# Wo's sums issued behind head 5, two tiles normalised by ScalarE, operands read from PSUM, last multiplications moved

## The diff under test

GpSimd issues the two first sums of Wo behind head 5's split instead of behind head 7's, the others between other products; the first block of Wo is loaded ahead of mod2; mod4, and the loads behind it, wait for later sums. ScalarE normalises tiles 6 and 7 with a shift computed by GpSimd. silu's rows are made by transposes, and copied to PSUM for gate parts 3 to 7. The gated output is written to PSUM and read there. The multiplications of heads 14 and 15 stand behind `route_weights` of tile 0.

```diff
@@ -55,6 +55,7 @@
 ITEMS = ["mod0", "mod1", "wq0", "wq1", "mod2", "mod3", "mod4", "mod5", "fw0", "fw1", "rb0", "rb1"]
 LB_AT = 3 * HID
 GROWS = (B + 1) * KC
+ACT_LN1 = (6, 7)
 
 
 def build(nc, x_d, c_d, wmod_d, wq_d, bq_d, z_d, wo_d, m_d, fw_d, lb_d, fb_d, map_d, out_d):
@@ -205,11 +206,13 @@
         mask_ready, zcol_ready, bias_set = sem("mask_ready"), sem("zcol_ready"), sem("bias_set")
         mod_done, mrow_ready, modT_done, mods_ready = sem("mod_done"), sem("mrow_ready"), sem("modT_done"), sem("mods_ready")
         srow_done, srow_ready, raw_ready = sem("srow_done"), sem("srow_ready"), sem("raw_ready")
+        psrow_ready = sem("psrow_ready")
         prod_ready, shift_sum = sem("prod_ready"), sem("shift_sum")
         gcol_ready, growT_done, grow_ready = sem("gcol_ready"), sem("growT_done"), sem("grow_ready")
         gate_out, gate_in = ([sem(f"{w}{g}") for g in range(2)] for w in ("gate_out", "gate_in"))
         st_ready, var_ready, rstd_ready, shift_ready = sem("st_ready"), sem("var_ready"), sem("rstd_ready"), sem("shift_ready")
         full_dve = sem("full_dve")
+        hn_act, shift1_ready = sem("hn_act"), sem("shift1_ready")
         hn_ready, t_done, full_ready, hi_ready, lo_ready = sem("hn_ready"), sem("t_done"), sem("full_ready"), sem("hi_ready"), sem("lo_ready")
         piece_in = [sem(f"piece_in{j}") for j in range(KC)]
         piece_done, piece_row_ready, pieceT_done, piece_ready = (
@@ -319,15 +322,15 @@
                 sp.dma_start(x_sb[:, t, :], x_d[t]).then_inc(x_in[t], 16)
             load("wq1")
             sp.dma_start(zin[:, :], z_d).then_inc(z_in, 16)
+            for a in range(2):
+                sp.dma_start(wosum[:, 4 * a:4 * a + 4, :], wo_d[0][:, a]).then_inc(wo_in[0][a], 16)
             load("mod2")
             sp.dma_start(mT[:, :, :], m_d).then_inc(m_in, 16)
             sp.dma_start(mapi[:, :], map_d.broadcast_to([P, NR])).then_inc(map_in, 16)
-            for a in range(2):
-                sp.dma_start(wosum[:, 4 * a:4 * a + 4, :], wo_d[0][:, a]).then_inc(wo_in[0][a], 16)
             load("mod3")
-            sp.wait_ge(wo_in[2][0], 16)
+            sp.wait_ge(wo_in[2][1], 16)
             load("mod4")
-            sp.wait_ge(wo_in[2][1], 16)
+            sp.wait_ge(wo_in[3][0], 16)
             sp.dma_start(fbias[:, :], fb_d.broadcast_to([P, FW])).then_inc(bias_in, 16)
             for name in ("mod5", "fw0", "fw1"):
                 load(name)
@@ -396,6 +399,12 @@
                 pool.tensor_scalar(rs[:, 1, 2, t:t + 1], mv[:, 1, t, 0:1], -1.0, rs[:, 1, 1, t:t + 1], ALU.mult,
                                    ALU.mult).then_inc(shift_ready, 1)
 
+            def shift1(t):
+
+                pool.wait_ge(rstd_ready, min(t // 2 + 1, 3))
+                pool.tensor_scalar(rs[:, 0, 2, t:t + 1], mv[:, 0, t, 0:1], -1.0, rs[:, 0, 1, t:t + 1], ALU.mult,
+                                   ALU.mult).then_inc(shift1_ready, 1)
+
             rstd(0, 0, 0, 2)
             rstd(1, 0, 2, TPB)
 
@@ -456,6 +465,10 @@
                 wq_lo(h)
                 if h == 5:
                     rstd(2, 0, TPB, TILES)
+                    shift1(6)
+                    shift1(7)
+                    wo_add(1, 0)
+                    wo_add(1, 1)
             def shift_product(n):
 
                 k, b = divmod(n, B)
@@ -463,16 +476,17 @@
                     landed(pool, "mod3")
                     pool.wait_ge(srow_ready, B)
                     pool.wait_ge(piece_ready, KC)
+                    pool.wait_ge(raw_ready, 3)
                 pool.tensor_tensor(shift_part(k, b), turned("mod3", k), srow[:, b, :], ALU.mult).then_inc(prod_ready, 1)
 
-            wo_add(1, 0)
-            wo_add(1, 1)
-            for n in range(4):
+            for n in range(2):
                 shift_product(n)
             wo_add(2, 0)
-            for n in range(4, 8):
+            for n in range(2, 5):
                 shift_product(n)
             wo_add(2, 1)
+            for n in range(5, 8):
+                shift_product(n)
             wo_add(3, 0)
             wo_add(3, 1)
             for n in range(1, HEADS, 2):
@@ -549,6 +563,11 @@
                 act.wait_ge(srow_done, b + 1)
                 act.activation(srow[:, b, :], ps_main[b][:, :], ACT.Copy).then_inc(srow_ready, 1)
 
+            def silu_bank(b):
+
+                act.wait_ge(lo_ready, TILES)
+                act.activation(ps_t[b][:, :], srow[:, b, :], ACT.Copy).then_inc(psrow_ready, 1)
+
             def shift_add(n):
 
                 k, b = divmod(n, B)
@@ -646,7 +665,7 @@
                 elif t == 1:
                     act.wait_ge(qn_ready, HEADS)
                 elif t == TILES - 2:
-                    act.wait_ge(og_ready, TILES)
+                    act.wait_ge(x2_ready, TILES)
                 else:
                     n = min(t, TILES - 2) - 1
                     act.wait_ge(fg_ready, 2 * min(n, TPB))
@@ -665,6 +684,11 @@
                 act.wait_ge(rmax_ready, t + 1)
                 act.activation(sm[:, t % 2, 0, 0:NR], ffn_bank(t)[1][:, FB + ER:FB + ER + NR], ACT.Exp,
                                bias=sms[:, t % 2, 0, 0:1], accum_out=sms[:, t % 2, 0, 1:2]).then_inc(rexp_ready, 1)
+
+            def ln1_apply(t):
+                act.wait_ge(shift1_ready, ACT_LN1.index(t) + 1)
+                act.activation(ln_tile(t), x_sb[:, t, :], ACT.Identity, bias=rs[:, 0, 2, t:t + 1],
+                               scale=rs[:, 0, 1, t:t + 1]).then_inc(hn_act, 1)
 
             for b in range(B):
                 silu_row(b)
@@ -680,6 +704,9 @@
                     den_rows(0)
                 if u == 15:
                     mod_evac(4)
+                if u == 8:
+                    for b in range(B):
+                        silu_bank(b)
                 for n in SHIFT_PARTS.get(u, ()):
                     shift_add(n)
                 for h in FOLD_STEPS.get(u - 1, ()):
@@ -689,6 +716,9 @@
                 if u == 12:
                     gate_row(0)
                 exp_q(u)
+                if u == 3:
+                    ln1_apply(6)
+                    ln1_apply(7)
                 for n in LN1_STEPS.get(u, ()):
                     ln1_chunk(n)
                 if 11 <= u < 15:
@@ -832,9 +862,12 @@
                 if n == 0:
                     landed(dve, "mod2")
                     dve.wait_ge(srow_ready, B)
+                if n == 3:
+                    dve.wait_ge(psrow_ready, B)
                 if n >= 2:
                     dve.wait_ge(raw_ready, n - 1)
-                dve.scalar_tensor_tensor(out=turned("mod2", k) if b else ps_mod[:, :], in0=turned("mod2", k), scalar=1.0, in1=srow[:, b, :],
+                dve.scalar_tensor_tensor(out=turned("mod2", k) if b else ps_mod[:, :], in0=turned("mod2", k), scalar=1.0,
+                                         in1=ps_t[b][:, :] if n >= 3 else srow[:, b, :],
                                          op0=ALU.mult, op1=ALU.mult, accum_out=gcol[:, 0, b, k:k + 1]).then_inc(raw_ready, 1)
 
             def sig_q(u):
@@ -923,9 +956,9 @@
                     oneh_table()
                 if u == 11:
                     gate_cols(0)
-                if u in (3, 4):
-                    apply(2 * u - 2)
-                    apply(2 * u - 1)
+                if u == 3:
+                    apply(4)
+                    apply(5)
                 if u == 8:
                     dve.memset(rfull[:, :], 0.0).then_inc(rfull_zero, 1)
                     dve.wait_ge(rfull_zero, 1)
@@ -961,9 +994,9 @@
                 dve.wait_ge(o_done, t + 1)
                 if t == 0:
                     dve.wait_ge(gate_in[0], 16)
-                dve.tensor_tensor(et[:, 0, :], o_bank(t)[:, :], gates[:, 0, b, :], ALU.mult).then_inc(og_ready, 1)
+                dve.tensor_tensor(o_bank(t)[:, :], o_bank(t)[:, :], gates[:, 0, b, :], ALU.mult).then_inc(og_ready, 1)
                 dve.wait_ge(og_ready, t + 1)
-                dve.tensor_tensor(x_sb[:, t, :], et[:, 0, :], x_sb[:, t, :], ALU.add).then_inc(x2_ready, 1)
+                dve.tensor_tensor(x_sb[:, t, :], o_bank(t)[:, :], x_sb[:, t, :], ALU.add).then_inc(x2_ready, 1)
                 dve.wait_ge(x2_ready, t + 1)
 
             def route_max(t):
@@ -1025,7 +1058,7 @@
                     hw_lo(s - 3)
                 if 1 <= s < TILES - 1:
                     ln2_lo(s - 1)
-                for n in {1: range(8, 12), 2: range(12, 16)}.get(s, ()):
+                for n in {1: range(8, 12), 2: range(12, 14)}.get(s, ()):
                     q_norm(n)
                 if s >= 2:
                     route_max(s - 2)
@@ -1035,6 +1068,9 @@
                     ffn_out(s - 3)
                 if 2 <= s < TILES - 1:
                     route_weights(s - 2)
+                if s == 2:
+                    q_norm(14)
+                    q_norm(15)
 
             route_max(TILES - 2)
             ln2_lo(TILES - 1)
@@ -1101,13 +1137,15 @@
 
                 pe.wait_ge(silu_ready, 2)
                 for k in range(KC):
```

(13 more changed lines are left out.)

## The program it belongs to

```python
mod = silu(c) @ wmod                      # c (2, 512), wmod (512, 6*512), six vectors per batch
sa, ca, ga, sb, cb, gb = mod parts; ga and gb are kept at least 0.25 away from zero
h = layernorm(x) * (1 + ca) + sa          # x (2, 512, 512)
q = elu(h @ Wq.T + bq) + 1                # heads 0, 4, 8, ..., 28 alone: 8 heads of 128
r = (q @ M) / (q . z + 1e-6)
x = x + ga * (repeat(r, 4 heads) @ Wo.T)
h = layernorm(x) * (1 + cb) + sb
p = softmax(h @ router_W.T + router_b); w = p summed onto 8 experts by expert_map
x = x + gb * (h @ base_W.T + base_b + 2 * sum_e w_e * (h @ A_e.T) @ B_e)
```

## Baseline

| what | before |
|---|---|
| median time of three runs | 171.66 us |
| profiled execution, its own time | 171.79 us |
| its span in the trace | 169.9 us |
| TensorE (PE) busy | 161.7 us, 95% |
| VectorE (DVE) busy | 116.3 us, 68% |
| GpSimd (POOL) busy | 97.7 us, 58% |
| ScalarE (ACT) busy | 83.5 us, 49% |
| bytes moved by DMA | 27.07 MB |
| granted TensorE clock | full, in all 40 slices |

### Profiler output for the unedited kernel

One profiled execution on the slowest core, in us unless ns is written; L12 is line 12 of the kernel. 1 busy time (PEld: TensorE's weight loads), 2 busy tenths in 40 slices (PEclk: granted clock), 3 DMA queues, 4 the chain that ended last, 5 costly groups with the idle time before them and its releaser, 6 DMA issues.

```text
span 169.9 us, 2506 instructions
## 1 busy us (share of the span) xinstructions
PE 161.7 (95%) x848; PEld 126.7 (75%) x848; DVE 116.3 (68%) x272; ACT 83.5 (49%) x178; POOL 97.7 (58%) x123
## 2 busy tenths in 40 slices
PE   6999999899999988999999999999999999999992
PEld 2565588788577653565488898898988989889992
DVE  3756589965989875366125799677666677667763
ACT  3034574699868465358111881643542515437620
POOL 3677789799901393509952269999244292537000
PEclk9999999999999999999999999999999999999999
DMA  6999969899999999973001950000101010010105
GB/s 172 294 373 405 418 270 417 291 208 214 212 193 251 249 240 259 344 237 123 0 8 29 405 233 21 0 0 2 66 0 62 2 62 4 3 58 0 62 0 185
DMA packets 7811, 27.07 MB, mean 159 GB/s; under 512 B 1628, under 2 KB 1904, under 8 KB 5880
## 3 DMA queue, kind: packets, MB, share of 16 engines
q1 hardware_dynamic: 6648, 20.63, 32.5%
q0 software_dynamic: 864, 6.29, 18.5%
q10 hardware_dynamic: 288, 0.01, 0.1%
HBM read 24.78 MB, written 2.14 MB: 158 GB/s over the span
## 4 chain that ended last, share of the span: by engine, by line
PE 58%; DMA 28%; POOL 5%; SPq 3%; DVE 2%; issue 1%; DVEq 0%; ACT 0%
PE bank L1220 26%; DMA wosum<-wo_dram 14%; DMA ring<-wmod_dram 8%; DMA ring<-wq_dram 6%; PE bank L1236 5%; PE bank L1238 5%; PE bank L1237 5%; PE bank L1199 4%; PE bank L1148 3%; PE bank L1257 3%; PE bank L1127 2%; SPq L302 2%; POOL gate_rep L466 2%; POOL WQ L423 2%; POOL ring L466 1%
## 5 line engine op out<-in xcount | busy, mean ns | idle before, releaser
L1148 PE MATMUL bank<-HT,WQ 128*128 128x512 f32 x192 | 48.4, 400 | 0.8 <-ACT HT L562 0.7
L1148 PEld LDWEIGHTS bank<-HT,WQ 128*128 128x128 f32 x192 | 35.0, 188 | 12.1 <-issue 3.5
L562 ACT ACTIVATE bank<-bank,mods 128x128 f32<-128x128 f32 (+1 forms) x39 | 17.0, 485 | 20.8 <-PE bank L1127 19.5
L1220 PE MATMUL bank<-MW_hi,ql 128*128 128x512 f32 x64 | 25.0, 391 | 0.0
L1236 PE MATMUL bank<-WQ,HT 128*128 128x328 f32 x64 | 21.2, 331 | 0.0
L1238 PE MATMUL bank<-WQ,HT 128*128 128x328 f32 x64 | 20.0, 313 | 0.0
L605 ACT ACTIVATE et<-bank,bqs 128x512 f32<-128x512 f32 x16 | 11.0, 687 | 16.9 <-PE bank L1148 16.5
L844 DVE SCALAR_TENSOR_TENSOR sig<-bank,bqs,et 128x512 f32<-128x512 f32 x16 | 11.9, 747 | 10.4 <-ACT et L607 10.3
L964 DVE TENSOR_TENSOR et<-bank,gate_rep 128x512 f32<-128x512 f32 x8 | 5.5, 690 | 14.5 <-PE bank L1220 14.5
L389 POOL TENSOR_SCALAR rs<-mv 128x1 f32<-128x1 f32 (+2 forms) x11 | 2.6, 241 | 21.7 <-DVE mv L755 21.4
L1237 PE MATMUL bank<-HT 128*128 128x328 f32 x48 | 15.0, 312 | 0.0
(11 more groups left out here) (158 smaller groups left out, 358.3 us busy)
## 6 DMA issues: line engine op xcount, KB each, us to landing
wosum<-wo_dram POOLq DMA_DIRECT2D x6, 1024.0 KB, 12.2
ring<-wmod_dram SPq DMA_DIRECT2D x4, 1024.0 KB, 12.8
x_sb<-x_dram SPq DMA_DIRECT2D x8, 256.0 KB, 7.5
ring<-wmod_dram SPq DMA_DIRECT2D x4, 512.0 KB, 8.7
wosum<-wo_dram SPq DMA_DIRECT2D x2, 1024.0 KB, 11.7
ring<-rscr SPq DMA_DIRECT2D x2, 1024.0 KB, 5.3
out_dram<-x_sb SPq DMA_DIRECT2D x7, 256.0 KB, 2.0
ring<-fw_dram SPq DMA_DIRECT2D x2, 655.0 KB, 9.8
```

The lines of the kernel that those rows point to most:

```text
L562: return act.activation(dst, src, ACT.Identity, bias=shift, scale=scale)
L1148: ins = pe.matmul(q_bank(u)[:, :], WQ[:, w, h, k, :], HT[:, b, half, k, :], start=(half == 0 and k == 0 and w == 0), stop=(half == 1 and k ...
L1220: ins = pe.matmul(o_bank(t)[:, :], lhs, MW[w][:, h, :], start=(h == 0 and a == 0 and w == 0), stop=(h == HEADS - 1 and a == 1))
```

## Expected

The prediction took TensorE to bound the kernel, with its idle time before 64 us to be won. Its terms, 1.5 + 0.6 + 0.4 + 0.1 = 2.6 us, of 171.66 left 169.0 us, range 167.5 to 171.0.

## Timing with the edit

The edit hardly moved the run time (-0.48%).

The changed kernel takes 170.26 us (median of 20 runs, 169.70 to 170.97) against 171.19 us before (20 runs, 170.00 to 175.18). The ratio is 0.9952, with a 95% interval of 0.9929 to 0.9975: a gain of about half a per cent, where 1.5% was forecast. The ratios leave out executions more than 1.5% above the fastest of their group (here the three longest of the twenty before; the other seventeen have a median of 171.07 us), while the medians and ranges in this document are over all executions.

The account below looks back on a forecast made before the run.

Parts of the forecast that it names:

- the wait at the first fold: TensorE stood 1.5 us at the first fold for the third sum of Wo's first half; all 1.5 us would go.
- the moved multiplications: Multiplications moved onto engines with slack after 64 us, while TensorE has work back to back; priced at nothing.
- The order of the sums: Wo's sums start about 3.7 us earlier, other loads held back; the fold's sum some 4 us earlier, its 1.5 us wait gone.
- The transposes of tiles 6 and 7: They waited 0.6 us for VectorE; ScalarE would give both tiles by about 30.3 us, ahead of TensorE: 0.6 us won.
- Query unit 10: Held about 0.4 us by unit 8's sig behind a 3.2 us gate part; about 0.7 us with PSUM: 0.4 us won.
- silu's rows: Cheaper rows take about 1 us off a 2.2 us block, but next steps wait for other things: at most 0.1 us.
- The strongest counter-case: mod2 lands some 5 us after VectorE reaches its first gate part, stalling queries 7 and 8 by 3 us or more: about 172.5 us.

## Afterwards

### Why the prediction was wrong

The forecast was 169.0 us, a gain of 2.6 us; measured were 170.26 us against 171.19, a gain of 0.93 us (ratio 0.9952, 0.9929 to 0.9975). The direction was right, the size was not. Two steps account for most of it: the wait at the first fold was priced at the 1.5 us of one trace, where a typical execution has some 0.7 to 1.4 us, and the moved multiplications were priced at nothing, where they cost 0.45 us.

The main cause of the measured gain is that TensorE no longer waits at the first fold for the third sum of Wo's first half: this sum landed at 64.37 us before and by 58.78 us after, and the wait of 1.5 us is gone. It needs two parts of the change together: the earlier order of the sums, with mod5 and the FFN's weights held back behind this sum, and silu's rows in PSUM. With these two alone the kernel took 170.01 us against 171.09, ratio 0.9945 (0.9916 to 0.9973), and on the same chip the full change took 169.91 us, 0.9940 (0.9915 to 0.9965). With the order alone it took 174.86 us (six runs, best 171.51) against 171.53 before, and with everything but the order 173.27 us, ratio 1.0045 (0.9992 to 1.0099): neither is a gain.

Point by point:

- **The fold's wait, forecast at 1.5 us.** The mechanism was right: no trace with the new order and the PSUM rows has this wait, and the sum came 5.6 us earlier (some 4 us foreseen). The size was taken from one trace, and this is the term that was most over-sized. A second trace of the unchanged kernel waits 0.5 us, with a span of 168.8 us instead of 169.9, and the kernel's spans over 29 executions run from 168.4 to 171.8 us. By span less wait (168.4 and 168.3 us), the median spans of 169.1 to 169.7 us stand for a typical wait of 0.7 to 1.4 us (an estimate; 0.7 to 0.9 us with the longest few executions left out). A wait that hangs on a DMA is a spread, and the change removes what its median has. It also narrows the times: 169.70 to 170.97 us after, 170.00 to 175.18 before.
- **The order of the sums, taken to be worth this by itself.** The prediction treated the order and the PSUM operands as separate terms. They are one. The new order put more of GpSimd's products beside VectorE's gate parts; with both operands in SBUF one gate part took 4.72 us instead of 0.69, and TensorE stood for 2.72 us behind unit 8's sig. With the row in PSUM the parts take 0.69 us beside the same products. The Trainium skill, "SBUF — State Buffer", section "SBUF: two separate sides", says that a VectorE instruction with two SBUF inputs and a GpSimd one that reads SBUF exclude each other on a shared pair of ports; the 4.72 and 0.69 us agree.
- **The transposes of tiles 6 and 7, forecast at 0.6 us.** This wait went as foreseen (0.63 us before, none after), and unit 5 ended 1.08 us earlier in the trace after. But 0.4 us of it came back as a stall before query unit 7: unit 5's sig was held up by a gate part of 1.80 us, which stands earlier now and met GpSimd's delayed split of head 7. Only gate parts 3 to 7 read PSUM; the first three still read SBUF twice.
- **Query unit 10, forecast at 0.4 us.** Wrong. The row of 0.37 us was read as a stall of TensorE; it is idle time of the weight loads, which overlap the matmuls. Of it 0.22 us reached the matmuls: the group of twelve with this unit took 3.22 us before and 3.00 after.

```profile
47.62 3.22 PE L1148 MATMUL bank<-HT,WQ 128*128 128x512 f32 x12
...
46.93 3.00 PE L1186 MATMUL bank<-HT,WQ 128*128 128x512 f32 x12
```

  The gain was gone two groups later: counted from TensorE's denominators behind unit 8 (43.45 us before, 42.75 after), the matmuls that take the denominators' rows start at 8.60 and 8.49 us, the next query group at 9.09 and 9.06, and ScalarE's first activation of unit 12 (59.73 and 59.02 us) at 16.28 and 16.27.
- **silu's rows, forecast at 0.1 us at most.** Off by 0.1 us: the first query unit ended 0.2 us earlier.
- **The moved multiplications, taken to have slack and priced at nothing.** Wrong, and it cost 0.45 us. They stand now between `route_weights` of tile 0 and the attention output of tile 3, where two of them took 2.01 us beside GpSimd; the low half for the first LoRA came late, and TensorE started it 0.4 us later (33.48 us behind the first projections instead of 33.08). From the first projections to the end the kernels with the old place take 89.55 to 89.58 us, and those with the new one 90.02 to 90.36 us (the full change 90.02 and 90.13). With the multiplications put back alone the kernel took 169.58 us, ratio 0.9910 (0.9873 to 0.9946), and its median span was 167.6 us against 168.0. The intervals of the two ratios overlap (0.9952, 0.9929 to 0.9975, for the full change), so the 0.45 us rests on the traces.

The sum as it came: in the two traces 2.47 us at the first projections (2.6 foreseen), less 0.45 us afterwards, which is the 2.0 us of the spans. The traced execution before took 171.79 us, 0.60 us above the median of 171.19, and the one after 169.86 us, 0.40 us below its median of 170.26: 1.93 - 0.60 - 0.40 = 0.93 us. For the 0.60 us, the fold's varying wait is the one cause that the runs show; the 0.40 us lie within the spread of the runs after and were not traced further. The forecast also started from 171.66 us, the median of three runs, where twenty gave 171.19.

The strongest counter-case, that mod2 lands late, did not come true: the first gate part started at 32.08 us, with no wait for mod2.

### What to carry to other kernels

Before pricing a wait that ends with a DMA, get its spread: the span of several executions less the wait in one trace tells what the typical execution has to give. Price the parts of a change together where they move work of GpSimd and VectorE against each other, since a reordering that is good for the DMA can line up two instructions that exclude each other. And an engine with slack on average has none at an instruction whose result TensorE needs soon: look at what stands behind the moved instruction and when its result is wanted.

### What the runs showed of the hardware

- A VectorE instruction with two SBUF inputs, 0.69 us alone, lasted 4.72 us beside a series of GpSimd products and ended about 0.5 us after the third of them: it did not get in between products that follow each other closely. With one input in PSUM it took 0.69 us beside the same products.
- One wait of 2.40 us in an otherwise full TensorE was followed by a granted clock of 0.50 (1.2 GHz) from about 64.5 to almost 68 us, and that cost 1.6 us beyond the wait. Waits of 0.5 and 1.5 us at the same place were followed by no lower clock in the traces of the kernel before, and neither was a wait of 2.72 us at another place, in the trace of the kernel with the order of the sums alone (1.00 in each microsecond from 42 to 60). So the length of the wait alone did not decide it.
- The same two accumulating DMAs of 1 MB took 10.41 and 12.86 us in one execution and 10.91 and 13.52 us in another, of one kernel. Issued earlier, and with the loads of mod5, the bias and the FFN's weights held back, the second took at most 10.04 us.
